# Experts' groups on one core: the order of DVE's work on the next position attention, the gates and the first group's hand-over

### What is the reference?

```python
# x: (8, 512, 128); S = 8 sequences, causal over s, 16 heads of 8
scores = einsum('sbnd,tbnd->bnst', q, k) / sqrt(8)
probs  = softmax(where(causal, scores, -inf))
attn   = einsum('bnst,tbnd->sbnd', probs, v).reshape(s, b, h) @ out_proj_w.T + out_proj_b
x1     = x + attn
hn2    = layernorm(x1, ln2_w, ln2_b)
rp     = softmax(hn2 @ router_w.T)
topw, topi = top_k(rp, 2)
gates  = sum(one_hot(topi, 8) * topw[..., None], axis=1)
hmid   = gelu(einsum('th,ehf->tef', hn2, w1))
y      = einsum('tef,efh->th', hmid * gates[:, :, None], w2)
return x1 + y
```

### What does the change do?

In the loop over the experts of each group, `e` counts experts. In all groups but the first, DVE takes the sums of the scores (`sum_qk`) one expert sooner and in smaller pieces, `score_max` with the third expert, `score_sum` with the sixth, the weighted sums (`sum_pv`) with the seventh, and with the last expert first `attention_out` and then the router's gates. Where there is no further position tile, the gates keep their place. In the first group `FIRST_STEP` goes from 4 to 5; `norm_x_mid` and `score_sum(0, 1)` come with the second expert, `turn_z2` and the copy of its result one expert later on TensorE and ScalarE, the preparation of the next group one expert later, its turn and routing at the same expert as before, and `finish` after the seventh expert in any case. No computation is added or removed.

```diff
-        STEP, FIRST_STEP = 1, 4
+        STEP, FIRST_STEP = 1, 5
...
-                    if first and e == 4:
+                    if first and e == 5:
                         act.wait_ge(z2_turned.sem, z2_turned.at(NB, 0))
                         act.activation(z2T, bank[1][:, :], ACT.Copy).then_inc(z2T_copied.sem, 1)
...
             router_gates(0, 0)
-            score_sum(0, 1)
...
                         if e == 1:
+                            norm_x_mid(NB)
+                            score_sum(0, 1)
                             sum_pv(0, 1, (HALF, HALF + 1))
                         if e == 2:
-                            norm_x_mid(NB)
                             sum_pv(0, 1, (HALF + 2, HALF + 3))
                             attention_out(0, 1)
-                        if e == 6:
+                        if e == step:
+                            project_att(g + 1, 1 - h)
+                            sum_qk(m + 1, h, own[0:2])
+                            e_normed(g + 1, 1 - h)
+                        if e == step + 1:
                             finish(NB)
-                    if ahead and e == step:
-                        project_att(g + 1, 1 - h)
-                    if ahead and e == step + 1:
-                        e_normed(g + 1, 1 - h)
-                    if pos and e == step + 1:
-                        sum_qk(m + 1, h, own[0:2])
-                    if pos and e == step + 2:
-                        sum_qk(m + 1, h, own[2:4])
-                        score_max(m + 1, h)
-                    if ahead and e == step + 3:
-                        router_logits(g + 1)
-                    if ahead and e == min(step + 5, EXP - 1):
-                        router_gates(g + 1, 1 - h)
-                        if pos:
+                            sum_qk(m + 1, h, own[2:4])
+                            score_max(m + 1, h)
+                        if e == step + 2:
+                            router_logits(g + 1)
                             score_sum(m + 1, h)
-                    if pos and e == EXP - 1:
-                        sum_pv(m + 1, h, own)
-                        attention_out(m + 1, h)
+                            sum_pv(m + 1, h, own)
+                            attention_out(m + 1, h)
+                            router_gates(g + 1, 1 - h)
+                    else:
+                        if pos and e == step - 1:
+                            sum_qk(m + 1, h, own[0:1])
+                        if ahead and e == step:
+                            project_att(g + 1, 1 - h)
+                        if pos and e == step:
+                            sum_qk(m + 1, h, own[1:2])
+                        if ahead and e == step + 1:
+                            e_normed(g + 1, 1 - h)
+                        if pos and e == step + 1:
+                            sum_qk(m + 1, h, own[2:4])
+                            score_max(m + 1, h)
+                        if ahead and e == step + 3:
+                            router_logits(g + 1)
+                        if pos and e == step + 4:
+                            score_sum(m + 1, h)
+                        if pos and e == step + 5:
+                            sum_pv(m + 1, h, own)
+                        if pos and e == EXP - 1:
+                            attention_out(m + 1, h)
+                        if ahead and e == (EXP - 1 if pos else step + 5):
+                            router_gates(g + 1, 1 - h)
...
-                    if first and e == 4:
+                    if first and e == 5:
                         turn_z2(NB)
-                    if first and e == TAIL_E + 1:
-                        pe.wait_ge(e_gelu_done.sem, e_gelu_done.at(0, 2 * TAIL_E))
-                        last_products()
                     if ahead and e == step + 1:
                         turn_att(g + 1)
                     if ahead and e == step + 2:
                         project_att(g + 1)
-                    if ahead and e == step + 4:
+                    if first and e == TAIL_E + 1:
+                        pe.wait_ge(e_gelu_done.sem, e_gelu_done.at(0, 2 * TAIL_E))
+                        last_products()
+                    if ahead and e == step + (3 if first else 4):
                         turn_e_z(g + 1)
-                    if ahead and e == step + 5:
+                    if ahead and e == step + (4 if first else 5):
```

### Where does the old version spend its time?

How to read it: one execution, slowest core, us unless ns; L and a number is a source line. 1 busy time by engine, 2 the same in 40 slices (tenths; PEclk the granted TensorE clock), 3 DMA queues, 4 the chain that set the end, 5 groups by cost and what they waited for, 6 DMA issues and landing times. The chain is left out here.

```text
span 1672.5 us, 32897 instructions
## 1 busy us (share of the span) xinstructions
PE 1503.3 (90%) x10332; PEld 928.0 (55%) x10332; DVE 1229.3 (74%) x2727; ACT 879.1 (53%) x2103; POOL 882.4 (53%) x939
## 2 busy tenths in 40 slices
PE   3489999999979779999999979899999978898985
PEld 1256666666644346666666654365555556675754
DVE  4578888888856468889888865556667685777754
ACT  1467777777742257777777752323333433343433
POOL 3468887888831168878888741124324443333410
PEclk9799999999989899999999989979999999999998
DMA  4010110111010001101110023000000000000001
GB/s 132 6 30 21 23 28 16 28 28 28 20 56 0 20 20 26 27 16 28 28 28 19 23 71 95 0 0 1 0 0 1 0 1 1 1 2 0 0 1 51
DMA packets 35683, 36.60 MB, mean 22 GB/s; under 512 B 6207, under 2 KB 25750, under 8 KB 35606
## 3 DMA queue, kind: packets, MB, share of 16 engines
q1 hardware_dynamic: 35606, 35.64, 8.4%
HBM read 14.66 MB, written 2.10 MB: 10 GB/s over the span
## 5 line engine op out<-in xcount | busy, mean ns | idle before, releaser
L986 ACT ACTIVATE scratch<-bank,big,scratch 128x128 f32<-128x128 f32 x512 | 229.1, 459 | 70.4 <-DVE big L1300 70.4
L711 POOL TENSOR_TENSOR scratch<-scratch,pow_half 128x8 f32<-128x8 f32 x128 | 212.1, 1657 | 10.8 <-POOL scratch L707 0.3
L738 POOL TENSOR_TENSOR big<-big 128x512 f32 (+1 forms) x128 | 163.1, 1274 | 24.2 <-DVE big L1318 13.1
L1775 PE MATMUL bank<-scratch 128*128 128x512 f32 x256 | 133.9, 627 | 26.1 <-DMA scratch<-big 16.9
L1148 ACT ACTIVATE scratch<-bank,scratch 128x512 f32<-128x512 f32 x128 | 82.0, 684 | 139.3 <-PE bank L2145 117.8
L1311 DVE TENSOR_TENSOR_SCAN big<-big,bank 128x512 f32<-128x512 f32 x128 | 152.9, 1195 | 2.3
L2145 PEld LDWEIGHTS bank<-scratch 128*128 128x128 f32 x1024 | 124.3, 194 | 28.2 <-issue 24.4
L1675 DVE SCALAR_TENSOR_TENSOR rot_raw<-bank,scratch,rot_raw 128x128 f32<-128x128 f32 x256 | 71.4, 341 | 91.2 <-PE bank L2145 91.1
L1841 PE MATMUL bank<-big,scratch 128*128 (+1 forms) x256 | 131.9, 597 | 0.0
L1892 PE MATMUL bank<-big,scratch 128*128 (+1 forms) x256 | 131.3, 595 | 0.3 <-DVE big L1318 0.3
L2136 PE MATMUL bank<-scratch 128*128 128x512 f32 x256 | 126.3, 628 | 3.6 <-ACT scratch L1148 2.2
(11 more groups left out here) (253 smaller groups left out, 3337.6 us busy)
## 6 DMA issues: line engine op xcount, KB each, us to landing
scratch<-scratch SPq DMA_DIRECT2D x112, 128.0 KB, 2.3
big<-in_L_attn_x SPq DMA_DIRECT2D x16, 256.0 KB, 4.4
scratch<-in_L_attn_W SPq DMA_DIRECT2D x4, 512.0 KB
scratch<-big SPq DMA_DIRECT2D x16, 128.0 KB, 2.3
out<-scratch SPq DMA_DIRECT2D x4, 512.0 KB, 3.2
scratch<-big SPq DMA_DIRECT2D x16, 127.8 KB, 2.3
scratch<-in_L_ffn_wqkv SPq DMA_DIRECT2D x2, 768.0 KB
scratch<-in_L_attn_h_w SPq DMA_DIRECT2D x4, 256.0 KB
```

The source lines that it names most:

```text
L711: pool.tensor_tensor(rnorm[:, m % 2, h8], sumsq_c[:, h8], pow_half[:, 0:HEADS], ALU.pow).then_inc(rnorm_done.sem, 1)
L738: pool.tensor_tensor(batch(y_all, b), batch(y_all, b), ch[:, s % 2], ALU.add).then_inc(y_added.sem, 1)
L986: ins = act.activation(probs[:, eo, r], bank[4 + eo][:, r * KEYS:(r + 1) * KEYS], ACT.Exp, scale=rnorm[:, m % 2, HEADS + h:HEADS + h + 1], ...
L1775: pe.matmul(bank[w][:, :], hpad[:, WIN + t * P:WIN + (t + 1) * P], wqkv[:, w], start=True, stop=True).then_inc(proj_filled.sem, 1)
```

### How long did it take before?

| | |
|---|---|
| median of 3 runs | 1672.29 us (1669.83 to 1676.05) |
| the profiled execution | 1674.26 us, span 1672.5 us |
| PE busy | 1503.3 us, 90% |
| DVE busy | 1229.3 us, 74% |
| ACT busy | 879.1 us, 53% |
| POOL busy | 882.4 us, 53% |
| mean granted clock of TensorE | 0.958 |

### Faster or slower?

The edit saved 1.7% of the run time.

| | before | after |
|---|---|---|
| median | 1673.93 us (1669.83 to 1676.05) | 1645.9 us (1644.31 to 1648.52) |
| ratio to before | | 0.9833, 95% interval 0.9813 to 0.9854 |
| span of the profiled execution | 1672.5 us | 1646.8 us |
| the experts' groups, first up product to last down product | 302.3 us | 274.7 us |
| TensorE busy in them | 264.5 us | 258.6 us |

What follows compares the result with a forecast made beforehand. The prediction took TensorE to set the pace around the experts, stopping at hand-overs between groups. Gains of 19.5 us (upper-half groups), 2.7 us (later lower-half groups) and 5 us (first group) summed to 27 us: 1645 us, range 1634 to 1660 us.

Steps and rivals of the forecast that it cites:

- The stop after each of the three upper-half groups shrinks from 6.1 to about 1 us: TensorE's stop before the next attention's transposes, waiting for Pool's staging: 6.1 to about 1 us, as staging comes 5 us sooner.
- The slow products behind these stops mostly go: Four products behind each upper-half group's stop: most of the slow stretch, about 1.7 us, goes; with the stops 3 x 6.5 = 19.5 us.
- The gates moved behind the attention's last product are what brings this: On DVE, 4.75 us of gates move behind the attention's last product, so the staging comes about 5 us sooner.
- a filled gap: On DVE, the sum of the exponentials moves into a gap ahead of the seventh expert; no size of its own.
- The gates are hidden, since TensorE needs the first sum only at its third product: Gates now precede the next group's first sum on DVE; TensorE needs it only at its third product, so no cost counted.
- The kernel could get slower, by 14 us: Counter-case: gates beside Pool's multiplying double their 4.75 us, TensorE waits after three groups, nothing gained elsewhere: 1686 us; slower 0.04.
- The two later lower-half groups give 1.36 us each: TensorE's 1.36 us stop at the hand-over after each of the two later lower-half groups goes: 2.7 us together.
- The first group gives 5 us: TensorE's 7.44 us stop before turning the last normalized tokens, which DVE makes one expert sooner: 5 us of it counted.
- the sum of 27 us: Total gain forecast for the experts' groups, from the upper-half, later lower-half and first groups: 27 us.

### Why was the prediction right, and where only by its sum?

The kernel went from 1673.93 to 1645.9 us because DVE finishes the next position attention sooner at the hand-over between groups, so that Pool stages it sooner and TensorE stops less: its waits for the staging fell from 25.7 to 4.9 us. The change in the groups after the first alone gave 20.4 us; the first group's part alone gave 9.4 us. The forecast was 1645 us.

- *The stop after each of the three upper-half groups shrinks from 6.1 to about 1 us.* Right: 6.12, 6.79 and 6.61 us became 0.80, 1.92 and 1.73 us, 15.1 us less in all, where about 15.3 was counted.
- *The slow products behind these stops mostly go.* Partly: the four up products behind the stops took 3.62, 3.39 and 3.03 us and now take 1.88, 3.39 and 1.88 us. Behind the stop of 1.92 us they are as slow as before.
- *The gates moved behind the attention's last product are what brings this.* Half right. With the gates alone put last in the groups after the first, the kernel gained 9.2 us; with the sums alone taken sooner 4.4 us; with both 20.4 us. The prediction put nearly the whole on the gates' 4.75 us and gave the sums only a filled gap. Moving the gates alone makes the first sum of the next group late: TensorE then stopped 2.8 us for it after each of the two later lower-half groups.
- *The gates are hidden, since TensorE needs the first sum only at its third product.* This step failed after the first group. The gates were priced at the 4.75 us of one group of the kernel before, of which one operation beside Pool already made 2.12; with Pool idle they took 3.0 us there. In their new place beside Pool's products they took 10.5 us, TensorE stopped 3.24 us for the sum, and its next twenty products took 6.9 instead of 3.8 us. With Pool's products held back until the gates were done, in this one group, the gates took 4.3 us, the stop was gone and the kernel took 1642.3 us, 5.4 us less than the change beside it on the same chip.
- *The kernel could get slower, by 14 us, if the gates took twice as long beside Pool and TensorE waited the extra time out after the first and the two later lower-half groups.* It came true as a mechanism: the gates took 10.5 us after the first group and 8.4 us after the two others. But TensorE's slack up to its third product took up all but a stop of 3.24 us after the first group, and after the two others nothing waited for the sum. The price was far too high.
- *The two later lower-half groups give 1.36 us each.* Those stops are gone (1.36 and 1.35 us to none), but 1.22 and 1.20 us come back in the following groups, before the transposes of the normalized tokens, so the term is 0.3 us instead of 2.7. The prediction had no term for the new stops. In the trace DVE goes from the gates to these tokens with no gap over 0.2 us, and both the longer gates (8.4 us instead of 3.0) and two of the sums that are now taken sooner (1.7 us) lie ahead of them; which of the two makes the stops stays open.
- *The first group gives 5 us.* The term was mis-sized both ways. The stop of 7.44 us became 1.47 us, and the one of 3.45 us at this group's own hand-over, which was not counted, is gone too; from the first up product to the transposes of the next attention in the second group TensorE needs 50.3 us instead of 60.8. About 3.7 us of these 10.5 come back in the second group by the stretched gates: with the first group's part alone the experts' groups are 6.9 us shorter in the profile.

So the sum of 27 us met the measured 28 us partly by luck. The upper-half groups gave about what was counted, but the first group gave 6.9 us instead of 5, an uncounted stop less an unhidden wait, and that made up for most of the 2.4 us that the later lower-half groups did not give.

The stretched operations are those with two inputs in SBUF. Three element-wise operations of the gates on 256 elements took 1.76 to 2.19 us beside Pool's products and each ended about 0.3 us after one of them, while the reduction of 256 elements, beside the product of 2.52 us, took 0.42 us. The Trainium skill says in "SBUF — State Buffer", section "SBUF: two separate sides", that VectorE, in an operation with two SBUF inputs, and GpSimd, in one that reads SBUF, lock one shared pair of ports against each other: the one that starts first has it for its whole instruction, and the other one blocks. This case's trace agrees in the times: 0.42 us undisturbed, and one operation for each product of Pool beside it; the ports themselves show in no trace.

What stays open: whether holding Pool's products back would pay in the other groups, and which of the first group's moves made its 9.4 us. No run took these apart.

### What carries over to other kernels?

When a block of work is moved within one engine's order, price it by what will run beside it in its new place, not by its duration in the old one: the gates went from 4.75 us (3.0 with Pool idle) to 10.5 us by moving next to Pool's multiplications. At a hand-over look for the one result that releases the next stage and put everything else behind it, and then find the next thing that the work just moved delays; here one move without the other gave 9.2 and 4.4 us, both 20.4. And a helper engine that starts sooner may do harm: holding Pool's multiplications back 2.5 us in one group gained 5.4 us.

### What did the runs show of the hardware?

- DVE's element-wise operations on two SBUF tiles of 128x256 took 0.42 us undisturbed and 1.76 to 2.19 us while Pool multiplied, about as long as the product of Pool that they ran beside (1.73 to 2.2 us). Even an operation on 32 elements (L1599) took 1.76 us there, and 0.19 us undisturbed. Pool itself was less affected: its product of 640 elements took 1.54 us undisturbed and 1.73 us beside the gates.
- TensorE's granted clock fell after some short stops. Over the twenty products behind the stop of 3.24 us (1413.38 to 1419.92) it was 0.53, nearly throughout the lower of its two levels, 1.2 GHz; over 1440 to 1447 us, with the stop of 0.80 us inside, it was 1.00. The length of the stop alone does not settle it: the same four up products took 3.39 us behind a stop of 1.92 us (granted clock 0.58 over 1507.95 to 1512) and 1.88 us behind one of 1.73 us, and with Pool's products held back in the second group 1.88 us behind a stop of 1.91 us in the same place (granted clock 1.00 over 1503 to 1508).
